# Graph layer kernel, second walk: loads of rows issued by ScalarE six spans ahead, SyncE left with the stores

### What does this kernel compute?

```python
transformed = h[src] @ W_conv + b_conv
for i in range(NUM_OBS):                       # 4 views
    v_rel = velocity_factor * jnp.minimum(dist_norm, v_obs[i])
    gamma = 1.0 / jnp.sqrt(1.0 - v_rel * v_rel)
    aberr = 1.0 / (gamma * (1.0 + v_rel * dir_sum))
    msgs = transformed * aberr
    agg = jax.ops.segment_sum(msgs, dst, num_segments=n_nodes)
...
```

### Which lines change?

SyncE's loop keeps only the stores, with no lag of four spans in its program; each store still waits for its sums and for the store before it. ScalarE, at the start of each span `g`, issues the load for span `g + 6` on its own DMA queue, behind the copy of that span's late indices and after a wait that the ring's buffer is free.

```diff
@@ -1676,7 +1676,6 @@
             with ExitStack() as ctx:
                 ALL = RING
                 AHEAD = 2
-                STORE_LAG = 4
                 put = [tensor(ctx, f"w_put{b}", [P, TPU, WIN]) for b in range(4)]
                 weighed = [tensor(ctx, f"w_weighed{b}", [P, TPU, VIEWS, WIN]) for b in range(4)]
                 total = [tensor(ctx, f"w_total{h}", [P, VIEWS, 2 * SPAN]) for h in range(TOTALS)]
@@ -1711,18 +1710,11 @@
                         sp.dma_start(aggT[:, :, bass.ds(base, SPAN)], total[h][:, :, 0:SPAN])\
                             .then_inc(stored, 16)
 
-                    def load(i, spans):
+                    def put_out(i, spans):
                         for s in range(spans):
-                            g = ALL * i + s
-                            if not (isinstance(i, int) and i == 0):
-                                sp.wait_ge(unit_summed, 2 * (g - ALL + 1))
-                                load_early_rows(sp, g, s)
-                            if not (isinstance(g, int) and g < STORE_LAG):
-                                store(g - STORE_LAG, (s - STORE_LAG) % TOTALS)
-
-                    rounds(sp, RR, load, RLAST, ALL)
-                    for g in range(NG - STORE_LAG, NG):
-                        store(g, g % TOTALS)
+                            store(ALL * i + s, s % TOTALS)
+
+                    rounds(sp, RR, put_out, RLAST, ALL)
                     sp.wait_ge(stored, 16 * NG)
 
                 @block.vector
@@ -1780,6 +1772,12 @@
                         act.wait_ge(late_in[s], 16 * LATES[s % 2] * i)
                         copy_late_indices(g, s)
 
+                    def load_rows(g, s):
+                        if isinstance(g, int) and not ALL <= g < NG:
+                            return
+                        after(act, unit_summed, 2 * (g - ALL + 1))
+                        load_early_rows(act, g, s)
+
                     def hold_scales(g, s):
 
                         after(act, by_vector, 2 * (g - TOTALS + 1))
@@ -1791,6 +1789,7 @@
                         for g, s, u, b in units(i, spans):
                             if b % 2 == 0:
                                 stage_late(g + LATE_AHEAD, i + (s + LATE_AHEAD) // ALL, (s + LATE_AHEAD) % ALL)
+                                load_rows(g + LATE_AHEAD, (s + LATE_AHEAD) % ALL)
                             if b % 2 == 0 and not (isinstance(g, int) and g + AHEAD >= NG):
                                 hold_scales(g + AHEAD, (s + AHEAD) % TOTALS)
                             act.wait_ge(put_ready, u + 1)
```

### What did one profiled run look like?

One profiled execution on the slowest core, in us unless ns is written; L12 is line 12 of the kernel. 1 busy time (PEld: TensorE's weight loads), 2 busy tenths in 40 slices (PEclk: granted clock), 3 DMA queues, 4 the chain that ended last, 5 costly groups with the idle time before them and its releaser, 6 DMA issues. The chain is left out here.

```text
span 4052.2 us, 112775 instructions
## 1 busy us (share of the span) xinstructions
PE 3308.9 (82%) x30227; PEld 3058.4 (75%) x30227; DVE 3124.5 (77%) x9490; ACT 2832.1 (70%) x6989; POOL 2715.2 (67%) x2871
## 2 busy tenths in 40 slices
PE   7777777777888880888888808984999999999998
PEld 5666666666777670888888807874999999999998
DVE  4888888888888888877777776874777777777776
ACT  4777778777778771777777604445777787878776
POOL 1677777777777773677777500776777777777775
PEclk9889999999888885999999959997999999999999
DMA  6444444444444442687878785874333333333332
GB/s 165 135 117 117 120 120 118 118 121 122 119 118 124 119 121 59 156 203 199 201 199 203 184 260 170 249 234 113 76 75 74 74 74 74 74 74 74 74 74 55
DMA packets 607943, 522.77 MB, mean 129 GB/s; under 512 B 336465, under 2 KB 501665, under 8 KB 607833
## 3 DMA queue, kind: packets, MB, share of 16 engines
q1 hardware_dynamic: 471000, 296.84, 26.6%
q0 software_dynamic: 91248, 188.95, 20.3%
q10 hardware_dynamic: 45585, 35.71, 2.8%
HBM read 343.60 MB, written 177.59 MB: 129 GB/s over the span
## 5 line engine op out<-in xcount | busy, mean ns | idle before, releaser
L998 POOL DMA_INDIRECT w_src_row<-node_table,w_at_src x1021 | 967.7, 948 | 329.8 <-issue 293.7
L2704 POOL DMA_INDIRECT edge_room<-h_table,g_at_dst x980 | 938.0, 957 | 319.1 <-issue 268.5
L1832 PE MATMUL w_pw<-w_weighed,w_row_in 128*128 128x224 f32 x3140 | 625.7, 356 | 129.5 <-ACT w_weighed L1799 127.5
L1832 PEld LDWEIGHTS w_pw<-w_weighed,w_row_in 128*128 128x128 f32 x3140 | 585.4, 190 | 169.8 <-issue 163.9
L1528 POOL DMA_INDIRECT w_row_in<-node_table,w_at_late x549 | 526.7, 959 | 248.6 <-issue 148.6
L2843 PE MATMUL g_ps<-edge_room,g_same 128*128 128x129 f32 x3920 | 481.4, 278 | 0.0
L2843 PEld LDWEIGHTS g_ps<-edge_room,g_same 128*128 128x128 f32 x3920 | 454.2, 192 | 0.0
L2939 DVE TENSOR_TENSOR g_pick<-g_sp,node_f 128x1024 bf16<-128x1024 f32 x196 | 239.4, 1222 | 261.8 <-PE g_sp L2807 242.6
L2927 DVE TENSOR_SCALAR g_same<-iota_f,g_lo,g_record 128x256 f32<-128x256 f32 x1176 | 408.5, 414 | 8.9 <-DVE g_lo L2917 8.8
L2855 PE MATMUL g_ps<-edge_room,g_win_same 128*128 128x129 f32 x3136 | 392.8, 278 | 1.8 <-ACT edge_room L2756 1.8
L1170 PE MATMUL w_rec<-w_vals,w_hot_wide 128*128 128x112 f32 x3140 | 386.8, 278 | 0.0
(11 more groups left out here) (325 smaller groups left out, 6367.2 us busy)
## 6 DMA issues: line engine op xcount, KB each, us to landing
gathered<-w_src_row SPq DMA_DIRECT2D x79, 462.0 KB
w_row_in<-gathered SPq DMA_DIRECT2D x79, 462.0 KB
aggT<-w_total SPq DMA_DIRECT2D x157, 224.0 KB
gathered<-w_src_row SPq DMA_DIRECT2D x78, 396.0 KB
w_row_in<-gathered SPq DMA_DIRECT2D x78, 396.0 KB
aggT<-w_zeros ACTq DMA_DIRECT2D x157, 159.5 KB
a_in<-aggT SPq DMA_DIRECT2D x50, 500.0 KB
a_again<-aggT SPq DMA_DIRECT2D x24, 1024.0 KB
```

Of the source, the lines that this page charges most:

```text
L998: pool.indirect_dma_start(src_row[q.h][:, k, :], None, node_table, bass.IndirectOffsetOnAxis(ap=at_src[q.h][:, k:k + 1], axis=0),).then_in ...
L1832: last = nc.tensor.matmul(pw[b % 4][:, :, :], row_in[s][:, b % 2 * TPU + k, 0:F], weighed[b % 4][:, k, :, :], start=(k == 0), stop=(k == T ...
L2704: pool.indirect_dma_start(h_row[r][:, j, 0:F], None, h1_table, bass.IndirectOffsetOnAxis(ap=at_dst[r][:, j:j + 1], axis=0),).then_inc(rows ...
```

### How long did it take before?

| | |
|---|---|
| time, median of 3 | 4045.23 us |
| the profiled execution: time / span | 4053.78 us / 4052.2 us |
| second walk: first and last store issued | 1635.4 us, 2336.7 us |
| in the 200 us from 1800 us: busy PE, DVE, ACT, POOL | 175.08, 156.32, 143.09, 146.91 us |
| same stretch: DMA share, GB/s | 0.80, 200 |
| same stretch: granted TensorE clock | 1.00 |
| SyncE's waits for the landing of a store, 1700 to 2330 us | 260.9 us, 139 times |

### What was predicted before the run?

The prediction took the second walk's serial chain of stores, 4.6 us a turn, as the bound. Added contention of 0.1 to 0.4 us over 149 turns, 15 to 60 us, with no gain, gave 4070 us, range 4015 to 4135.

### What happened to the run time?

The edit cost 1.0% of the run time.

The changed kernel takes 4086.6 us (median of 4 runs, 4083.21 to 4089.86), the kernel before 4043.39 us on the same chip (4 runs). The ratio is 1.0101, 95% interval 1.008 to 1.0123: slower by about 43 us (36 us between the two profiled executions).

The account below looks back on a forecast made before the run.

Parts of the forecast that it names:

- The serial chain of stores sets the pace: Second walk: each store waits for the one before to land, 4.6 us a turn; SyncE without loads frees nothing.
- Issuing on ScalarE is hidden in its idle time: Second walk: ScalarE has over 1 us idle a span, so an issue of some 0.35 us costs nothing.
- The load will share the DMA engines with the store just when its data moves: Second walk: issued from ScalarE's queue, the load competes with the store's data, 0.1 to 0.4 us more a turn.
- It would be issued some 0.7 us after the landing: Second walk, ScalarE: the load's issue comes after the shift and the copy of the indices, some 0.7 us after a landing.
- 0.1 to 0.4 us more a turn, 15 to 60 us: Second walk: estimated added contention per turn of the store chain, over 149 turns, with no gain on the way.
- The load stands behind the store in one queue and mostly can't overtake it: Kernel before, SyncE's queue: the load is issued 1.2 us behind the store; other traffic costs about 1.2 us a turn.
- The strongest way to the other side: Second walk: the load's own queue shortens the turn until GpSimd's gathers bound, gain about 30 us, 4015 us; chance of faster 0.25.

### Why was the prediction right, and where it was off?

The main cause of the outcome: ScalarE, released by the same landing that lets SyncE issue the next store of totals, issues the load only 0.25 us behind that store on a queue of its own, so that the load's data moves beside the store's. The store's data then takes 2.5 us instead of 1.2 us (means), in a chain in which each store waits for the one before to land. The time from the last packet to the next issue became 1.1 us shorter, and what is left, 0.26 us in each of 156 turns, is the loss. With nothing changed but the moment of the load's issue, to the end of the span, the kernel took 4059.06 us against 4103.28 us on the same chip, where the kernel before took 4066.79 us.

- *The serial chain of stores sets the pace, so freeing SyncE and removing the stores' lag brings nothing.* Right, nearly. With the loads put back on SyncE's queue and no lag in the program, the kernel took 4004.94 us against 4004.63 us of the kernel before on that chip; but there the gathers of GpSimd bounded the walk, at a turn of about 4.2 us, and would have hidden a gain. The better witness is the chip with the slower turns. With SyncE free of loads, no lag and the load issued by ScalarE at the end of the span, the kernel took 4059.06 us against 4066.79 us: 8 us, 0.2%, is all that came of it.
- *Issuing on ScalarE is hidden in its idle time.* Right: in that same run ScalarE issues every load, and the kernel loses nothing. With the loads cut to one tile, the changed kernel took 4001.12 us, and 4002.27 us with the same cut and the loads on SyncE, though there the gathers bounded the walk.
- *The load will share the DMA engines with the store just when its data moves.* Right: in the median turn all 128 packets of the load start between the first and last packet of the store, 7 of them before the change. The Trainium skill says in "DMA: Bandwidth & Descriptors", "Queues, rings and completion order", that each DMA engine takes turns between the queues that have work, a packet at a time. The trace agrees that the queues share the engines: for 3.6 us of one turn the queues of SyncE, ScalarE and GpSimd have 22.5%, 35.0% and 36.3% of them; the records don't name the engine of a packet, so the taking of turns itself is not seen. The section "Issuing engines are not separate DMA queues" of the same page of the Trainium skill says that issuing on several engines only saves the time on the sequencer. Here that time was off the path, and the move cost 43 us.
- *It would be issued some 0.7 us after the landing, behind the shift and the copy of the indices.* Too late by half. Counted as the forecast did, from the start of the shift that the landing releases, the load followed after 0.30 and 0.39 us (1899.97 to 1900.27, 1905.49 to 1905.88), since its issue waits neither for the end of the shift nor for the copy. The point before leans on this. In 12 turns of the changed kernel the load came 0.66 us behind the store's issue; in them 30 of its packets at most started inside the store's data, which took 1.07 us. At the moment that the forecast names, the load might mostly have missed the store's data, so that it hit it was in part luck. What such a turn would have cost stays open: the 12 took 4.51 us, 12 like them on another chip 4.84 us.
- *0.1 to 0.4 us more a turn, 15 to 60 us.* Right as a net sum: 0.27 us, 42.7 us over the walk, where the middle of the estimate is 37 us. The stated 4070 us was 17 us low; the time was inside the range. But the price was meant for the sharing alone, and that measured 1.3 us a turn. The sum came out because 1.1 us came back elsewhere, as the next point shows; that is luck.
- *The load stands behind the store in one queue and mostly can't overtake it.* Right as said, 13 of 128 packets (mean) started inside the store's data; but the sum missed a term. In the kernel before 2.0 us (mean) passed from a store's last packet to the next issue, against 1.2 us in the last turns, where no load or gather ran. With the load beside the store, it was 0.9 us. So the change gave back 1.1 us here of the 1.3 us that it cost in the data. Neither the one queue nor the load alone explains the 2.0 us. In the 12 turns of the changed kernel just named, in which the load moved behind the store but in another queue, the time was 2.1 us. And with the loads cut to one tile on SyncE's queue a store landed 1.34 us after its last packet, with whole loads there on the same chip 1.46 us (means, from the semaphore records, which in the kernel before have the landing 0.21 us ahead of the next issue). Why it takes as long as 2.0 us, and why less with the load beside it, is not shown. For transfers that GpSimd issues, the Trainium skill ("DMA: Bandwidth & Descriptors", "Anatomy of one DMA — SWDGE (gpsimd) path") puts most of a transfer's fixed cost of about 2 us on the receipt of the last write. These stores are issued by SyncE, and no run here splits their time behind the last packet, 1.2 us of the 3.3 us of a turn with no load or gather.
- *The strongest way to the other side, a shorter turn on a queue of its own down to the gathers' bound.* As forecast it did not come: the turn grew. With the load at the end of the span, still on a queue of its own, the kernel was 0.2% faster than before (ratio 0.9979, interval 0.997 to 0.9989), far from that bound.

### What carries over to other kernels?

Where small transfers form a chain, each waiting for the last one's landing, look at when any other transfer is issued against them. Here a load behind the chain's store in its queue left the store's data nearly alone (1.2 us, against 0.9 us in the last turns, where nothing else ran), while one in another queue, released by the same landing, stretched it to 2.5 us; in another queue but 2.2 us later it was 1.5 us. Moving an issue to another engine is thus first a change of moment and of order, and only then one of the issuing engine's time; if it must move, place it where its data falls between two links of the chain. Price both parts of a link: its data, and the time from its last packet to its landing, since here the one grew by 1.3 us and the other shrank by 1.1 us. And see what bounds next before pricing a gain: on one of the chips the gathers bounded the walk at a turn of 4.2 us, 6% below the 4.5 us.

### What did the runs show of the hardware that was not expected?

- The last packet of a store is far from its landing: to the next issue pass 1.2 us in the last turns, without a load or a gather, 2.0 us with a load behind it in the same queue, 2.1 us in 12 turns with the load behind it in another queue, 0.9 us with the load moved beside it (means).
- ScalarE's DMA issue did not wait for the instructions ahead of it: the load was issued 0.30 us after the start of a copy of 0.57 us, and ahead of the next copy, which stands before it in the program.
- A load's packets of 3168 and 3696 B took 202 and 236 ns (means) behind the store in one queue, 152 and 185 ns beside it in another; the store's of 448 B took 25 ns in both. The medians of the load's packets are 125 and 145 ns in both kernels: the difference is in the long ones, and on another chip the load behind the store took 171 and 207 ns, so the place is not all of it. The loads' part of the DMA share fell from 0.39 to 0.28 while they moved 97 and 91 GB/s, and with it the whole share from 0.80 to 0.70 while the walk got slower: a lower share was no sign of relief.
- The same kernel took 4043, 4005 and 4067 us in three sessions, at least two of them on different chips. The difference is in the walk too: its turn was 4.50 us in the first, and 4.23 us with the loads put back on SyncE in the second. What is a gain on one chip can be hidden by the gathers on another, so only ratios of one chip are compared here.
